# Windowed-attention stage of a Swin-style pipeline: four fully written-out engine programs replaced by a hardware loop of twelve steps

## The chip, the cores and the metric

The kernel runs on one core of a Trainium2 chip. The metric is the device time of one execution in microseconds. The core's engines each have their own instruction stream and meet only through semaphores: TensorE (PE; its weight loads are listed apart as PEld), VectorE (DVE), ScalarE (ACT), GpSimd (POOL) and SyncE (SP), which here only issues transfers.

## The reference

Four convolution or attention blocks run one after the other on a tensor of 2 x 192 x 112 x 112. The change touches the first half of the first block, attention in 8x8 windows:

```python
h = _layernorm(xw, ln1_g, ln1_b)
qkv = (h @ qkv_w).reshape(-1, N, 3, nh, hd)
q, k, v = (qkv[:, :, 0], qkv[:, :, 1], qkv[:, :, 2])
attn = jax.nn.softmax(jnp.einsum('bnhd,bmhd->bhnm', q, k) * scale, axis=-1)
o = jnp.einsum('bhnm,bmhd->bnhd', attn, v).reshape(-1, N, C)
a = o @ proj_w + proj_b + xw
```

with C = 192, 8 heads of 24, and 64 tokens in a window. After it come the MLP of that block, an edge filter with a 1x1 fusion, a depthwise 7x7 block with a 192-768-192 MLP and a global response norm, and a depthwise 13x13 sum of branches.

## The kernel before, in words

`build` calls the stages in order: `prepare`, `attention`, `mlp`, `sobel`, `depthwise` (7), `hidden`, `response_norm`, `project`, `depthwise` (13). Tokens are handled in blocks of two windows: 128 tokens on the partitions, NB = 196 blocks.

`attention` is a software pipeline. Each engine has a function `body(t)` that is called once per step t; a step does the norm's statistics of block t, the transposes of the pair t-2, t-1 (at even steps), V and half of Q and K of block t-3, the scores of t-5, the transposes of the probabilities of t-6, the product with V of t-7, the transposes of its result t-8, and the projection of t-9. So there are 196 + 9 steps. `Step` holds the number of the step as g * unroll + j, with g a Python 0 or a loop's register; `t.n` is that number and `t.buf(ring)` is j modulo the ring, so buffers are always chosen when the program is built.

PE's order within a step is: transposes (lines L537, L538, even steps only), projection (L546, L547), product with V (L557), transposes of the result (L567), transposes of the probabilities (L575), scores (L593), V (L603), Q and K (L611). Ahead of each group it waits for up to five semaphores (for example those at L586 and L588, ahead of the scores, and L545, L553 and L554, ahead of the projection and the product). DVE's step begins with the statistics (L410, L416) and ends with the maximum and the subtraction of the softmax (L447, L451), ACT's holds the exponential, and copies from PSUM (among them L479, whose output the next transposes and the scores' bank depend on). POOL computes the reciprocal standard deviation and the normalised blocks of a pair (L369, L373, L380).

SP's program is written out step by step, in both kernels. Its step j waits for the statistics of step j-3, loads block j of x, and, for j from 16 to 143, issues one of 128 transfers from DRAM to DRAM (`expand`) that widen the depthwise filters' taps for the later stages.

All the other stages use `run_steps(eng, count, unroll, head, lag, body)`: the first `head` steps are written out, then comes a hardware loop `Fori` whose body is `unroll` steps written out, then the `lag` steps of the tail. In `mlp` the loop's body is 14 pairs of blocks, in `hidden` 6, in `sobel` and `depthwise` a few steps. `attention` calls `unrolled` instead, which writes out every step; there every awaited number is a constant in the instruction. In a `Fori` body the awaited numbers depend on g, and are computed in registers by the engine's sequencer.

Of the kernel before, what the change touches and what calls it, by code (L numbers as in the profile page):

```python
# [26 lines left out]
NB = IMG * PER  # L27
# [63 lines left out]
def run_steps(eng, count, unroll, head, lag, body):  # L91
# [6 lines left out]
            body(Step(g, head + j, unroll))  # L98
    for j in range(count, count + lag):
        body(Step(0, j, unroll))  # L100


def unrolled(count, lag, body):

    for j in range(count + lag):
        body(Step(0, j, 2 * count))


def at_hand(eng, value):

    return value if isinstance(value, int) else eng.snap(eng.to_reg(value))


def view(ap, dims, shift=0):

    return bass.AP(ap.tensor, ap.offset + shift, [list(ap.ap[0])] + [list(d) for d in dims])
# [150 lines left out]
def attention(nc, a, d, X, PS, expanded, stack):  # L267
# [47 lines left out]
    q = {x: s.sem(x) for x in names}  # L315
    LOADS = 3 + 3 + 6 + 1 + 1
    READY = 4 + 4 * 2
    HEAD, LAG = 16, 9

    with nc.Block() as block:  # L320
        @block.sync
        def _(sp):
            w = a["L0_conv_qkv_w"]
            sp.wait_ge(q["cleared"], 1)
            for at_, (lo, hi), slot in (((0, 128), (0, 128), 0), ((0, 64), (128, 192), 1), ((64, 128), (128, 192), 1)):
                sp.dma_start(raw[at_[0]:at_[1], slot, 0:QK].rearrange("p (h e) -> p h e", e=32)[:, :, 0:HD],
                             w[lo:hi, 0:2 * C].rearrange("p (h e) -> p h e", e=HD)).then_inc(wloaded, 16)
                sp.dma_start(raw[at_[0]:at_[1], slot, QK:W], w[lo:hi, 2 * C:3 * C]).then_inc(wloaded, 16)
                for i, name in enumerate(("ln1_g", "ln1_b")):
                    sp.dma_start(gb[at_[0]:at_[1], i, slot:slot + 1], a["L0_conv_" + name][lo:hi].rearrange("(p o) -> p o", o=1)).then_inc(wloaded, 16)  # L330
            sp.dma_start(wp[0:CH, :, :], a["L0_conv_proj_w"].rearrange("(k p) n -> p k n", k=KC)).then_inc(wloaded, 16)
            sp.dma_start(pbrow[96:97, :], a["L0_conv_proj_b"].partition_broadcast(1)).then_inc(wloaded, 16)

            def body(t):
                freed = at_hand(sp, t.n - XR + 1)
                if t.reached(4):
                    sp.wait_ge(q["stats"], t.n - 3)
                if t.reached(XR):
                    sp.wait_ge(q["resid"], freed)
                sp.dma_start(x[:, t.buf(XR), :], d["x"][bass.ds(t.n, 1)].rearrange("o p c -> (o p) c")).then_inc(loaded[t.buf(4)], 16)  # L340

            for j in range(NB):
                body(Step(0, j, 2 * NB))
                if 0 <= j - HEAD < EXPANSIONS:
                    expand(sp, d, j - HEAD, expanded)

        @block.gpsimd
        def _(pool):
            nc.gpsimd.memset(p[:, :, :], 0.0).then_inc(q["cleared"], 1)
            nc.gpsimd.memset(mhalf[:, :], -0.5).then_inc(ready, 1)  # L350
            nc.gpsimd.memset(vbd[:, :, :, :, :, :], 0.0).then_inc(ready, 1)
            pool.wait_ge(q["cleared"], 1)
            pool.wait_ge(ready, 2)
            nc.gpsimd.memset(ot[96:97, :, 0, :], 1.0).then_inc(ready, 1)
            pool.wait_ge(ready, 3)
            nc.gpsimd.memset(ident[:, :], 0.0).then_inc(q["cleared"], 1)
            pool.wait_ge(q["cleared"], 2)
            nc.gpsimd.affine_select(out=ident[:, :], in_=ident[:, :], compare_op=ALU.not_equal, fill=1.0, base=0,
                                    pattern=[[-1, 128]], channel_multiplier=1).then_inc(ready, 1)

            def body(t):
                if t.j % 2 == 0 or not t.inside(NB):
                    return
                u = t.pair()
                both = slice(t.buf(4) - 1, t.buf(4) + 1)
                reached = at_hand(pool, t.n + 1)
                pool.wait_ge(ready, READY)
                pool.wait_ge(q["aggr"], reached)
                nc.gpsimd.tensor_scalar(ve[:, :], mv[:, both, 1], 1e-5, None, ALU.add).then_inc(q["var_ok"], 1)  # L369
                pool.wait_ge(q["var_ok"], u.n + 1)  # L370
                if t.reached(2):
                    pool.wait_ge(q["xn_ready"], t.n - 1)
                nc.gpsimd.tensor_tensor(rs[:, :], ve[:, :], mhalf[:, :], ALU.pow).then_inc(q["rstd"], 1)  # L373
                reached, freed = at_hand(pool, u.n + 1), at_hand(pool, u.n)
                pool.wait_ge(ready, READY)
                if u.reached(1):
                    pool.wait_ge(q["xt"], freed)
                pool.wait_ge(q["rstd"], reached)
                for i in range(2):
                    nc.gpsimd.tensor_scalar(xn[:, i, :], x[:, t.buf(XR) - 1 + i, :], mv[:, t.buf(4) - 1 + i, 0:1], rs[:, i:i + 1],  # L380
                                            ALU.subtract, ALU.mult).then_inc(q["xn_ready"], 1)
            unrolled(NB, 0, body)

        @block.vector
        def _(dve):
# [20 lines left out]
            def body(t):  # L406
# [37 lines left out]
                if b.inside(NB):  # L444
# [4 lines left out]
                    if b.reached(3):  # L449
                        dve.wait_ge(q["pt"], b.n - 2)  # L450
                    nc.vector.tensor_tensor(p[:, b.buf(3), :].rearrange("p (h e m) -> p h e m", h=4, e=2), s4,  # L451
                                            view(mx[:, b.buf(2), :], [[2, 4], [1, 2], [0, 64]]), ALU.subtract).then_inc(q["shifted"], 1)
            unrolled(NB, LAG, body)

        @block.scalar
        def _(act):
            act.wait_ge(q["weights"], 1)
            act.wait_ge(ready, READY)

            def body(t):  # L460
                b = t.back(6)
                if b.inside(NB):
                    act.wait_ge(q["shifted"], b.n + 1)
                    nc.scalar.activation(p[:, b.buf(3), :], p[:, b.buf(3), :], ACT.Exp, scale=float(HD) ** -0.5).then_inc(q["probs"], 1)
                b = t.back(2)
                if b.inside(NB) and b.j % 2 == 0:
                    u = b.pair()
                    act.wait_ge(q["xt"], u.n + 1)
                    if u.reached(2):
                        act.wait_ge(q["qk"], u.n * 2 - 2)  # L470
                        act.wait_ge(q["v"], u.n * 2 - 2)
                    nc.scalar.activation(ha[0][:, u.buf(2), :], psT[:, 0:256], ACT.Identity)
                    nc.scalar.activation(hb[0:64, u.buf(2), :], psT[0:64, 256:512], ACT.Identity).then_inc(q["h_high"], 1)
                b = t.back(8)
                if b.inside(NB):
                    act.wait_ge(q["ot"], b.n + 1)
                    if b.reached(2):
                        act.wait_ge(q["proj"], b.n - 1)
                    nc.scalar.activation(ot[0:CH, b.buf(2), :, :], psOT.rearrange("p (k n) -> p k n", k=KC), ACT.Identity).then_inc(q["ot_ready"], 1)  # L479
                b = t.back(6)  # L480
                if b.inside(NB) and b.j % 2 == 0:
                    act.wait_ge(q["pt"], b.n + 1)
                    if b.reached(2):
                        act.wait_ge(q["pv"], b.n - 1)
                    nc.scalar.activation(pt[:, b.buf(2), :, :].rearrange("p h n -> p (h n)"), psPT, ACT.Identity).then_inc(q["pt_ready"], 1)
                b = t.back(3)
                if b.inside(NB):
                    act.wait_ge(q["v"], b.n + 1)
                    if b.reached(4):
                        act.wait_ge(q["pv"], b.n - 3)  # L490
                    for w in range(2):
                        for e in range(2):
                            src = psV[64 * w:64 * w + 64, :].rearrange("p (e h c) -> p e h c", e=2, h=4)[:, e]
                            last = nc.scalar.activation(vbd[64 * e:64 * e + 64, b.buf(4), w, :, e, 0:HD], src, ACT.Identity)  # L494
                    last.then_inc(q["v_ready"], 1)
                    u, half = b.pair(), b.j % 2
                    act.wait_ge(q["qk"], u.n * 2 + half + 1)
                    if u.reached(2) and not half:
                        act.wait_ge(q["scores"], u.n * 2 - 2)
                    for i in range(2):  # L500
                        ch = 2 * half + i
                        nc.scalar.activation(qk[:, u.buf(2), ch, :], psQK[i], ACT.Identity, bias=qbias[:, ch:ch + 1]).then_inc(q["qk_ready"], 1)
            unrolled(NB, LAG, body)

        @block.tensor
        def _(pe):
# [22 lines left out]
            def body(t):  # L529
# [66 lines left out]
                if b.inside(NB):  # L596
# [13 lines left out]
                        for j, (hc, wc) in enumerate(parts):  # L610
                            last = nc.tensor.matmul(psQK[i], wc[:, ch * 128:ch * 128 + 128], hc, start=(j == 0), stop=(j == 4))  # L611
                    last.then_inc(q["qk"], 1)
            unrolled(NB, LAG, body)

# [930 lines left out]
```

## Time and profile before

| | us |
|---|---|
| three runs | 3891.36, 3891.83, 3895.3 |
| median | 3891.83 |
| the profiled execution: time | 3895.3 |
| the profiled execution: span | 3893.4 |
| attention stage: PE's first step begins at | 70.7 |
| attention stage: PE's last step ends at, about | 1069 |
| PE busy in the span | 3587.0 (92%) |
| DVE, ACT, POOL busy in the span | 2273.2, 1870.5, 1460.1 |
| mean granted TensorE clock | 0.971 |

Times in the rows are counted from the start of the span. "Busy" of PE is the union of its matmuls, whose ends are modelled. Register, branch and semaphore instructions are carried out by an engine's sequencer (PEldq, DVEq and so on in the views of one line); they are not counted as busy. "issue" as the releaser of a wait means that no semaphore explains it.

### The profile page before, as it was taken

Reading aid. Unit: us, or ns where it says so; the run is one execution under the profiler, and the core shown is the slowest. Engines: PE = TensorE matmul, PEld = TensorE weight load, DVE = VectorE, ACT = ScalarE, POOL = GpSimd, SP = SyncE. Lnnn points to the kernel's source line nnn. Section 1 sums busy time; section 2 is a strip of 40 time slices with the busy share of each in tenths; the row PEclk is TensorE's granted clock in tenths of the full one; section 3 lists DMA queues with packets and bytes.
Section 4 is the critical chain, followed back from the end, with each engine's and each line's share of the span. In section 5 each row is a group of like instructions: output and inputs, shape, how many; then the busy total and the mean of one; then the engine's idle time right before and its main releaser. Section 6 shows DMA issues by size and latency. Waiting matters only on the chain. (4 is left out here: it accounts for less than half of the span.)

```text
span 3893.4 us, 102381 instructions
## 1 busy us (share of the span) xinstructions
PE 3587.0 (92%) x32726; PEld 3444.6 (88%) x32726; DVE 2273.2 (58%) x5683; ACT 1870.5 (48%) x5600; POOL 1460.1 (38%) x2721
## 2 busy tenths in 40 slices
PE   2999999999979999999778869998999989999999
PEld 2888888888779999999768869997999989999999
DVE  2777666677645555655478964443999821114444
ACT  1666666666534444444334444443999800003444
POOL 2333232233134444444222225554444323335555
PEclk9999999999989999999888989998999999999999
DMA  2455677600011111111166655553777788887887
GB/s 71 152 193 193 223 264 263 222 23 23 11 30 45 51 44 51 49 45 51 55 180 194 197 166 150 149 148 84 195 197 199 199 242 250 253 252 246 268 266 223
DMA packets 439329, 595.38 MB, mean 153 GB/s; under 512 B 39186, under 2 KB 292884, under 8 KB 439060
## 3 DMA queue, kind: packets, MB, share of 16 engines
q1 hardware_dynamic: 413716, 572.31, 49.4%
q10 hardware_dynamic: 25344, 19.27, 1.6%
q8 instruction: 194, 3.18, 0.3%
q14 instruction: 75, 0.61, 0.1%
HBM read 432.71 MB, written 290.88 MB: 186 GB/s over the span
## 5 line engine op out<-in xcount | busy, mean ns | idle before, releaser
L1243 PE MATMUL PS<-dw_xc,dw_mats 128*128 128x182 f32 (+1 forms) x2304 | 554.7, 322 | 29.1 <-DVE dw_mats L1193 22.0
L1243 PE MATMUL PS<-dw_xs,dw_mats 128*128 128x182 f32 (+1 forms) x2304 | 553.7, 322 | 0.0
L1176 POOL COPY dw_xs<-X 64x168 f32 (+1 forms) x768 | 425.6, 554 | 302.2 <-PE PS L1243 240.5
L1243 PEld LDWEIGHTS PS<-dw_xc,dw_mats 128*128 128x128 f32 x2304 | 401.9, 190 | 29.7 <-issue 29.7
L910 PE MATMUL PS<-mlp_w,mlp_hid 128*128 128x192 f32 x2352 | 414.2, 326 | 0.5 <-ACT mlp_hid L763 0.5
L1243 PEld LDWEIGHTS PS<-dw_xs,dw_mats 128*128 128x128 f32 x2304 | 401.5, 190 | 0.0
L1474 PEld LDWEIGHTS PS<-gain,down_hid 128*128 128x128 f32 x2352 | 383.9, 191 | 4.3 <-DMA down_hid<-scratch_hid 4.3
L1474 PE MATMUL PS<-gain,down_hid 128*128 128x192 f32 x2352 | 384.1, 327 | 3.8 <-DMA down_hid<-scratch_hid 3.8
L1190 DVE COPY dw_xc<-X 128x196 f32 (+1 forms) x384 | 155.6, 405 | 393.5 <-PE PS L1243 383.8
L1207 ACT ACTIVATE dw_mats<-dw_raw 128x224 f32<-128x224 f32 (+1 forms) x384 | 163.7, 426 | 451.7 <-DMA dw_raw<-scratch_wide 421.4
L910 PEld LDWEIGHTS PS<-mlp_w,mlp_hid 128*128 128x128 f32 x2352 | 378.6, 190 | 0.8 <-ACT mlp_hid L763 0.8
L1115 PE MATMUL PS<-sobel_wf,sobel_edge 96*128 96x192 f32 (+1 forms) x1568 | 292.0, 352 | 89.1 <-DVE sobel_edge L1054 85.8
L1115 PEld LDWEIGHTS PS<-sobel_wf,sobel_edge 96*128 96x128 f32 (+1 forms) x1568 | 285.6, 208 | 95.5 <-issue 95.4
L494 ACT ACTIVATE att_vbd<-PS 64x96 f32<-64x96 f32 x784 | 195.2, 249 | 251.8 <-PE PS L603 245.0
L763 ACT ACTIVATE mlp_hid<-PS,mlp_b 128x256 f32<-128x256 f32 x588 | 247.0, 471 | 107.6 <-PE PS L754 107.6
L369 POOL TENSOR_SCALAR att_ve<-att_mv 128x2 f32<-128x2 f32 x98 | 22.5, 229 | 666.5 <-DVE att_mv L416 666.5
L867 DVE TENSOR_TENSOR mlp_x<-PS,X 128x192 f32<-128x192 f32 x196 | 70.2, 358 | 332.6 <-PE PS L910 325.2
L1462 DVE TENSOR_TENSOR X<-PS,down_x 128x192 f32 (+1 forms) x196 | 70.2, 358 | 317.9 <-PE PS L1474 313.1
L763 ACT ACTIVATE hid_hid<-PS,hid_b 128x256 f32<-128x256 f32 x588 | 236.9, 471 | 34.8 <-PE PS L754 34.8
L817 POOL COPY X<-mlp_x 128x192 f32 (+1 forms) x196 | 105.2, 537 | 319.6 <-DVE mlp_x L867 318.7
L1193 DVE COPY dw_mats<-dw_raw 128x224 f32<-128x224 f32 (+1 forms) x384 | 217.4, 566 | 4.0 <-DMA dw_raw<-scratch_wide 3.8
L1220 ACT ACTIVATE X<-PS,dw_brow 128x196 f32 (+1 forms) x192 | 115.8, 603 | 216.2 <-PE PS L1243 216.2
(220 smaller groups left out, 9741.5 us busy)
## 6 DMA issues: line engine op xcount, KB each, us to landing
scratch_wide<-scratch_taps SPq DMA_DIRECT2D x64, 1188.0 KB, 7.3
dw_raw<-scratch_wide SPq DMA_DIRECT2D x192, 396.0 KB, 4.1
scratch_hid<-hid_hid SPq DMA_DIRECT2D x196, 384.0 KB, 3.7
down_hid<-scratch_hid SPq DMA_DIRECT2D x196, 384.0 KB, 4.0
scratch_wide<-scratch_taps SPq DMA_DIRECT2D x64, 828.0 KB, 5.2
dw_raw<-scratch_wide SPq DMA_DIRECT2D x192, 276.0 KB, 2.8
sobel_xu<-scratch_u SPq DMA_DIRECT2D x56, 420.0 KB, 4.2
sobel_xv<-scratch_v SPq DMA_DIRECT2D x56, 420.0 KB, 4.8
```

The costliest lines, as they stand in the source:

```text
L494: last = nc.scalar.activation(vbd[64 * e:64 * e + 64, b.buf(4), w, :, e, 0:HD], src, ACT.Identity)
L763: last = nc.scalar.activation(hid[:, m, :], self.psU[i][:, e * 256:(e + 1) * 256], ACT.Gelu, bias=self.b1[:, m:m + 1])
L817: nc.gpsimd.tensor_copy(at(X, b.n), x1[:, b.buf(2), :]).then_inc(q["kept"], 1)
L910: last = nc.tensor.matmul(psD[i], hid[:, p.buf(2), m, i * 128:(i + 1) * 128], w2[:, m, :], start=(m == 0), stop=(m == MC - 1))
L1115: last = nc.tensor.matmul(psF(t, j), edge[0:rows, t.buf(2), e, j, :], wf[0:rows, e, :], start=(e == 0), stop=(e == 2 * KC - 1))
L1176: last = nc.gpsimd.tensor_copy(dst[:, :, h:h + BX - 1], src[:, :, 1 - h:BX - h])
L1190: nc.vector.tensor_copy(xc[:, b.buf(R)].rearrange("p i y x -> p (i y x)"), X[:, :, bass.ds(t.n, 1)].rearrange("p b o -> p (b o)"))\
L1193: nc.vector.tensor_copy(mats[:, b.buf(R), 0, held, :], toeplitz(b, 0)).then_inc(q["mats_a"], 1)
L1207: nc.scalar.activation(mats[:, b.buf(R), 1, held, :], toeplitz(b, 1), ACT.Identity).then_inc(q["mats_b"], 1)
L1220: nc.scalar.activation(dst, src, ACT.Identity, bias=brow[:, bass.ds(c.n, 1)]).then_inc(q["result"], 1)
L1243: last = nc.tensor.matmul(ps(b)[:, :, ylo:yhi, :], m, src[sh][:, :, ylo + oy:yhi + oy, :], start=(i == 0), stop=(i == 5))
L1474: last = nc.tensor.matmul(PS[:, b.buf(R), 0:C], hid[:, b.buf(R), m, :], gain2[:, img, m, :], start=(m == 0), stop=(m == MC - 1))
```

## The change

The function `unrolled` is removed, and POOL, DVE, ACT and PE of `attention` run their `body` through `run_steps` with head 16 and unroll U = 12: 16 steps written out, a loop of 15 rounds of 12 steps, and the same tail of 9 steps. 12 is a multiple of every ring of buffers in the stage. SP stays written out; its steps get unroll 12 instead of 392, which with g = 0 changes no number in them.

```diff
-def unrolled(count, lag, body):
-
-    for j in range(count + lag):
-        body(Step(0, j, 2 * count))
...
-    HEAD, LAG = 16, 9
+    HEAD, LAG, U = 16, 9, 12
...
             for j in range(NB):
-                body(Step(0, j, 2 * NB))
+                body(Step(0, j, U))
                 if 0 <= j - HEAD < EXPANSIONS:
...
-            unrolled(NB, 0, body)
+            run_steps(pool, NB, U, HEAD, 0, body)
...
-            unrolled(NB, LAG, body)
+            run_steps(dve, NB, U, HEAD, LAG, body)
...
-            unrolled(NB, LAG, body)
+            run_steps(act, NB, U, HEAD, LAG, body)
...
-            unrolled(NB, LAG, body)
+            run_steps(pe, NB, U, HEAD, LAG, body)
```

`run_steps` is not changed:

```python
def run_steps(eng, count, unroll, head, lag, body):
    assert (count - head) % unroll == 0
    for j in range(head):
        body(Step(0, j, unroll))
    with eng.Fori(0, (count - head) // unroll) as g:
        for j in range(unroll):
            body(Step(g, head + j, unroll))
    for j in range(count, count + lag):
        body(Step(0, j, unroll))
```

## Rows read from the trace of the kernel before

**Rows 1.** Busy time by stretch: attention, twice (loaded, quiet), then mlp.

```profile
core 0: us, PE busy (x) PEld busy (x) DVE busy (x) ACT busy (x) POOL busy (x), PEclk, DMA share, GB/s
90.00:400.00 310.00, 296.11 (x4703) 257.76 (x4700) 218.05 (x532) 205.91 (x595) 94.90 (x128) 1.00 0.53 177
400.00:780.00 380.00, 356.65 (x5583) 309.99 (x5581) 258.49 (x635) 246.10 (x710) 109.72 (x148) 1.00 0.73 243
820.00:1040.00 220.00, 211.00 (x3361) 184.16 (x3362) 154.46 (x376) 147.19 (x426) 65.24 (x88) 1.00 0.08 21
1110.00:1900.00 790.00, 783.45 (x5827) 776.85 (x5826) 452.29 (x1092) 371.52 (x1128) 336.96 (x748) 1.00 0.16 46
```

**Rows 2.** PE's waits in attention, 60 to 1060: total us, times, longest.

```profile
PE PS L593 <- ACT att_ot L479: 23.1, 98, 0.4
PE PS L593 <- issue: 21.0, 100, 0.9
...
PE PS L603 <- issue: 2.9, 2, 1.8
```

**Rows 3.** The loops' branches, lines L96: count, ns min/median/max; PE in mlp.

```profile
L96 PEldq COMPARE_BRANCH  x6: 83/3573/4041, 1299.7 to 1890.8; - x6
```

**Rows 4.** The same line for PE in sobel, then DVE in mlp.

```profile
L96 PEldq COMPARE_BRANCH  x12: 76/208/233, 2031.8 to 2301.7; - x12
```
```profile
L96 DVEq COMPARE_BRANCH  x6: 50/56/67, 1305.0 to 1896.1; - x6
```

**Rows 5.** PE's waits in mlp, 1110 to 1900.

```profile
PE PS L725 <- issue: 6.5, 5, 1.6
```

**Rows 6.** DMA queues in attention, 820 to 1040, and in mlp, 1110 to 1900.

```profile
q8 instruction: 28, 0.46, 0.8%
```
```profile
q8 instruction: 58, 0.95, 0.5%
```

**Rows 7.** DMA queues in mlp, 1299.7 to 1300.7, then 1300.8 to 1301.8.

```profile
q1 hardware_dynamic: 105, 0.31, 97.4%
```
```profile
q8 instruction: 1, 0.02, 5.9%
```

**Rows 8.** DMA queues, 717.2 to 721.2, then 721.2 to 722.2.

```profile
q1 hardware_dynamic: 427, 1.19, 92.1%
```
```profile
q8 instruction: 1, 0.02, 6.1%
```

**Rows 9.** PE in order of time around 723 (start us, us, instruction, idle before).

```profile
719.20 0.49 PE L547 MATMUL PS<-att_wp,att_ot 96*128 96x192 f32 x2
...
723.64 0.36 PE L603 MATMUL PS<-att_wa_hi,att_ha_hi 128*128 128x192 f32 x1 [1.84 <-issue]
...
727.46 0.84 PE L547 MATMUL PS<-att_wp,att_ot 96*128 96x192 f32 x2
...
732.52 0.49 PE L547 MATMUL PS<-att_wp,att_ot 96*128 96x192 f32 x2
```

**Rows 10.** Busy time in one short stretch behind that.

```profile
724.88:728.29 3.41, 3.41 (x17) 2.89 (x15) 0.00 (x0) 2.50 (x8) 0.00 (x0) 0.50 0.26 83
```

**Rows 11.** Line L535, PE's first wait of a step, in 199.5 to 201.

```profile
L535 PEldq EVENT_SEMAPHORE  x1: 51/51/51, 200.1 to 200.1; - x1
```

**Rows 12.** PE in order of time, the end of that step and the next one's start.

```profile
200.12 0.36 PE L603 MATMUL PS<-att_wa_hi,att_ha_hi 128*128 128x192 f32 x1
...
201.83 0.28 PE L611 MATMUL PS<-att_hb,att_wb_lo 128*128 128x256 f32 x1
201.95 0.27 PE L537 MATMUL PS<-att_ident,att_xn 128*128 128x128 f32 x1
```

**Rows 13.** DMA's busy tenths in 40 slices: 190.3 to 195.3, 551.3 to 556.3, 795.5 to 800.5.

```profile
DMA  5894998898899989989963100000101000004769
```
```profile
DMA  5798999999999999898899995323244597110000
```
```profile
DMA  0000000000000000000000000000000000016942
```

**Rows 14.** DVE in order of time, then lines L545, L553, L554 in 206 to 208.

```profile
206.16 0.69 DVE L451 TENSOR_TENSOR att_p<-PS,att_mx 128x512 f32<-128x512 f32 x1
```
```profile
L545 PEldq EVENT_SEMAPHORE  x1: 51/51/51, 206.9 to 206.9; - x1
```
```profile
L553 PEldq EVENT_SEMAPHORE  x1: 51/51/51, 207.0 to 207.0; - x1
```
```profile
L554 PEldq EVENT_SEMAPHORE  x1: 51/51/51, 207.1 to 207.1; - x1
```

## The prediction, made before the changed kernel was run

> **What bounds the kernel now.** I read the table of busy time by stretch first. In attention, PE is busy for 211.00 of 220 us, DVE for 154.46, ACT for 147.19 and POOL for 65.24 [rows 1]: PE sets the pace. A step has 75 matmuls (x3361 in 220 us is 44.8 steps), so it takes 4.91 us in the quiet stretch from 820 on, and 5.10 us in the stretch from 400 to 780 (x5583 is 74.4 steps), where SP's wide transfers keep the DMA engines at 0.73. PE's waits come second [rows 2]. Nearly all of them are the 0.2 us ahead of the scores (98 and 100 times), where PE waits for ACT's copy L479 or for its own sequencer. Beyond those, two stalls at L603, up to 1.8 us, have "issue" as their releaser: no semaphore explains them.
>
> They are late code. Queue q8 carries PE's instructions: 28 packets in 44.8 steps [rows 1, 6], or 0.63 a step. Before the L603 that starts at 723.64 with 1.84 us idle ahead of it [rows 9], the data queue had been at 92% from 717.2 to 721.2, with no q8 packet, and one came in the microsecond after 721.2 [rows 8]. So a code packet waits until the data traffic thins out, and PE runs on about 2.4 us after the packet's start. The last view is the loops' branches, because mlp already has a loop of the kind that attention is to get.
>
> **What a back edge costs.** The new loop has 15 rounds, so 14 taken branches on each engine. DVE's branch takes 56 ns in mlp, with a body of 14 pairs [rows 4], and DVE, ACT and POOL are idle for 30% of a step or more [rows 1], which hides it. I cost their branches at 0; without that cover they would be 14 x 0.056 = 0.8 us.
>
> PE's branch is another matter. With sobel's small body it takes 208 ns [rows 4], with mlp's large body a median of 3573 ns (the 83 ns is the last, not taken) [rows 3], and PE then stood idle 5 times, 6.5 us in all, 1.3 us each [rows 5]. The rest lay behind matmuls already queued. Which of the two will attention's body be like? In mlp, 790 us is 94.6 pairs (8.35 us each), and 58 packets give 8.6 a round of 14 pairs, one of which is the branch's own refetch; attention's 12 steps hold 12 x 0.63 = 7.5 packets, with more for the register instructions. It is a body of mlp's size, so I expect mlp's behaviour. The Trainium skill (Runtime: NRT & Kernel Launch, Instruction fetch mechanics) says that a taken branch to a target outside the fetched window stalls on a DMA fetch, and gives PE room for 2048 instructions. Mlp's round, counted from the code, is some 1850 instructions, so by that room PE's branch would be free and the sum below would lose its largest term. The trace disagrees, with 3573 ns, and decides.
>
> The 3573 ns split in two. At mlp's branch (1299.7) data traffic was at 97% until about 1300.7, and the q8 packet came in the next window [rows 7]: 1.1 us of waiting for the traffic, then 2.4 us from the packet's start until PE's sequencer runs on, the same 2.4 as at 721.2. In attention I place the branch at the end of an odd step, which is where PE's sequencer was at 200.1 (L535) [rows 11], 1.75 us before PE itself got there (L537 at 201.95) [rows 12]: those 1.75 us are the cover.
>
> - Four back edges (about 795 to 973) fall after the last wide transfer. DMA is idle at that phase of the step [rows 13]: 0.3 (request) + 2.4 + 0.3 (first instructions) - 1.75 = 1.25 us. 4 x 1.25 = 5 us.
> - Ten (about 190 to 735) fall beside the wide transfers. At 190.3 the branch's moment coincides with the start of such a transfer, and DMA stays busy for 2.8 us; at 551.3 for 3.0 us, with lighter traffic for 1.3 us after it (a slice is 0.125 us) [rows 13]. I take 2.8 us for the first five and 4.0 us for the other five: 2.8 + 2.4 + 0.3 - 1.75 = 3.75, and 4.95. Together 43.5 us. The bounds are 1.25 us each (the fetch goes ahead of the data) and 7 us each (the traffic never thins).
> - The clock. After the 1.84 us gap, the stretch 724.88 to 728.29 has the granted clock at 0.50, 1.2 instead of 2.4 GHz [rows 10]. The two steps from 719.20 to 732.52 took 13.32 us [rows 9], against 2 x 4.91 undisturbed: 3.5 us lost, of which 1.84 was the gap, so the slow clock cost 1.65 us. Mlp's gaps of 1.3 us left its clock at 1.00 [rows 1, 5]. So I charge 1.65 us to the ten long gaps (16.5 us) and nothing to the four short ones. Bounds: 0, and 1.65 for each of two such stretches.
>
> Back edges: 5 + 43.5 + 16.5 = 65 us.
>
> **What the loop's waits cost.** In the loop, awaited numbers sit in registers. PE's sequencer then has some register instructions in every step, as ACT, DVE and POOL have. Three of PE's in a row stand at 206.9, 207.0 and 207.1 (L545, L553, L554) [rows 14]: 0.1 us each from start to start. Most run ahead of PE and are covered, by up to the 1.75 us above. Two places have no cover. One is the wait ahead of the scores, where PE idles at each step already [rows 2]. The other is the odd steps' projection: DVE's L451 ends at 206.85 and L545 is through at 206.9 [rows 14], with PE's last queued matmul ending just then. One more sequencer instruction behind the releaser costs 0.1 us a step; 180 steps in the loop: 18 us. Bounds: 0 if all sums are done ahead of the wait, and three instructions or 54 us. I take 18, since the compiler can put sums on either side of the wait. Late behind PE are only the other engines, which have slack. DVE gets such instructions too; with 65.5 of 220 us idle [rows 1] they are covered, except on that same chain from scores to projection, which the bound contains.
>
> **What is saved, and what else.** DVE, ACT and POOL no longer fetch code inside the loop; nothing in PE's waits names them as late for that, so 0. PE fetches as before, and more instructions per step bring the packets closer together: in the loaded stretch, where a step already takes 0.19 us longer than in the quiet one, I add 5 us (0 to 20). SP's instructions, the transfers, the matmuls and the buffers are the same, nothing is moved past another queue, and all other stages are untouched.
>
> **The sum**, against the profiled execution of 3895.3 us (span 3893.4; median of the runs 3891.8): 65 + 18 + 5 = 88, so 3983; the median of the runs shown is 3.5 us lower, so I predict 3980.
>
> **The rivals.**
> - Cheap back edges: the branch's fetch overtakes the data traffic, and the gaps are too short to bring the clock down. 14 x 1.25 = 18 us, and up to 35 with the waits' arithmetic: 3905 to 3930. For it: mlp's branch began its packet 1.1 us after the branch beside full traffic. Against it: that traffic ended just then.
> - The arithmetic binds: three instructions behind each late wait, 54 us, with the back edges as forecast: 65 + 54 + 15 = 134, or 4026. For it: PE has waits of up to five semaphores ahead of the scores. Against: mlp keeps PE at 783.45 of 790 us with such waits [rows 1].
> - The other side, faster: attention's code stays at hand after the first round, as sobel's does. Then branches cost 208 ns under 1.75 us of cover, and PE's late code disappears: 74.4 x 0.19 = 14 us in the loaded stretch and 62.7 x 0.03 = 2 before it [rows 1], so 3875. It decides if the body is below the size at which code is kept; sobel's is, mlp's is not, and attention's 7.5 packets are at mlp's. This is also where the room that the Trainium skill gives PE (same page and section) would lead.
> - No change: kept code and the waits' arithmetic cancel, or everything is covered: 3885 to 3899.
>
> **How the numbers follow.** Forecast, between 3935 and 4015: 0.55. Cheap back edges, 0.2. Arithmetic or long traffic, above 4015: 0.15. Faster, 0.06. No change, 0.04. A measurement of this kernel tells about 0.2%, 8 us, from none. The range 3915 to 4050 holds the first three but for their ends. Slower gets 0.9.
>
> **What would show it.** PE's line L96 in attention has 15 branches, 14 of 2.7 us or more, six or more us beside the transfers. PE's waits show "issue" at L537 14 times, over 3 us for ten of them and near 1.2 us for four; PEclk falls to 0.5 behind the long ones. The quiet steps inside a round take 4.9 to 5.1 us. The prediction is wrong if L96 is at 0.2 us, if the gaps beside the transfers are no longer than the quiet ones, or if steps inside rounds take more than 5.2 us in the quiet stretch.

## The result and the profile after

The changed kernel takes 3985.53 us (median of four runs, 3978.23 to 3987.84), against 3891.84 us (3891.36 to 3895.3) for the kernel before on the same chip: the ratio is 1.0238, with a 95% interval of [1.0222, 1.0252]. It is slower by about 94 us. The forecast was 3980. Two of its terms were nearly right, three were far off, and the errors cancel; the sum below shows which.

The profiled execution took 3982.27 us, with a span of 3980.3 against 3893.4, so 86.9 us longer. Attention, from PE's first matmul to its last, lasts 1097.7 us (56.0 to 1153.7) instead of 1014.2 (55.2 to 1069.4). All the other stages keep their lengths within 3 us: mlp takes 848.2 us after 845.4. So the whole loss lies inside attention.

PE's waits in attention, 60 to 1160, then those before 860 and behind it (line numbers are now 6 lower: L531 was L537, L587 was L593, L597 was L603); total us, times, longest. They answer to [rows 2].

```profile
PE PS L531 <- issue: 52.9, 14, 6.2
PE PS L587 <- ACT att_ot L473: 27.3, 103, 0.4
PE PS L587 <- issue: 15.9, 82, 0.3
...
PE PS L597 <- issue: 0.5, 2, 0.2
```
```profile
PE PS L531 <- issue: 44.9, 10, 6.2
```
```profile
PE PS L531 <- issue: 8.0, 4, 2.3
```

The one new wait is at L531, the first matmul of a step, 14 times, and "issue" says that no semaphore explains it. The waits ahead of the scores (L587) are what they were, 43 us in all against 44.

The branches themselves, line L96 of PE in attention, up to 860 (beside the wide transfers) and after it (count, ns min/median/max). They answer to [rows 3].

```profile
L96 PEldq COMPARE_BRANCH  x10: 5442/5786/7658, 195.1 to 802.8; - x10
```
```profile
L96 PEldq COMPARE_BRANCH  x4: 3317/3468/3834, 870.8 to 1055.3; - x4
```

One back edge as an example: PE in order of time around the branch that starts at 461.4 and lasts 5780 ns (start us, us, instruction, idle before).

```profile
462.91 0.28 PE L605 MATMUL PS<-att_hb,att_wb_lo 128*128 128x256 f32 x1
467.48 0.45 PE L531 MATMUL PS<-att_ident,att_xn 128*128 128x128 f32 x1 [4.29 <-issue]
...
467.93 0.42 PE L531 MATMUL PS<-att_ident,att_xn 128*128 128x128 f32 x1
...
481.85 0.27 PE L531 MATMUL PS<-att_ident,att_xn 128*128 128x128 f32 x1
...
491.69 0.27 PE L531 MATMUL PS<-att_ident,att_xn 128*128 128x128 f32 x1
```

The sequencer meets the branch at 461.4, while PE still has 1.8 us of queued matmuls. Those end at 463.2, and PE then stands still until 467.48. The last three rows show a second loss: the pair of steps from 467.93 takes 13.92 us, the next pair 9.84. The first pair ran with a slow clock, as a stretch of 10.3 us shows (us, busy times, granted clock, DMA share, GB/s); this answers to [rows 10].

```profile
467.20:477.50 10.30, 10.02 (x81) 8.75 (x81) 3.50 (x9) 3.59 (x11) 1.82 (x3) 0.50 0.28 93
```

What the branch waits for is in the DMA queues of 461.4 to 463.0, 463.0 to 464.0 and 464.0 to 466.0 (packets, MB, share), which answer to [rows 7, 8].

```profile
q1 hardware_dynamic: 204, 0.45, 88.9%
```
```profile
q1 hardware_dynamic: 158, 0.33, 84.5%
q8 instruction: 1, 0.02, 8.0%
```
```profile
q1 hardware_dynamic: 32, 0.05, 8.5%
q8 instruction: 1, 0.02, 4.9%
```

Here is the same at a quiet branch, the one at 932.2 of 3317 ns, in 932.2 to 933.2 and 933.2 to 934.2.

```profile
q1 hardware_dynamic: 7, 0.00, 4.2%
```
```profile
q8 instruction: 1, 0.02, 6.0%
```

With the data queues empty, the code packet starts about 1.0 us behind the branch and PE's sequencer runs on 2.3 us later. Beside a wide transfer two code packets start while the sequencer stands at the branch: one 1.0 to 1.8 us behind it, with q1 at 85 to 90% in the example, and one 2.4 to 5.3 us behind it, at about the time when the traffic thins out; the sequencer runs on 2.4 to 3.0 us after the second. At the first five branches the second packet starts within 0.4 us of the first one's end, so these rows alone don't tell whether it waited for data or for the packet ahead of it. The last experiment below decides that. All 14 edges, from the trace (start of the branch, its length, PE's idle time, and the length of the stretch with the granted clock at 0.50 that follows, in us):

| branch | length | PE idle | slow clock |
|---|---|---|---|
| 195.1 | 5.44 | 3.97 | 3.4 |
| 260.3 | 5.52 | 4.03 | 10.2 |
| 328.1 | 5.73 | 4.24 | 10.2 |
| 396.3 | 5.45 | 3.96 | 3.4 |
| 461.4 | 5.78 | 4.29 | 10.2 |
| 530.0 | 7.66 | 6.17 | 6.8 |
| 597.9 | 5.79 | 4.30 | 10.2 |
| 666.3 | 6.22 | 4.74 | 10.2 |
| 734.6 | 6.12 | 4.63 | 10.2 |
| 802.8 | 6.06 | 4.58 | 10.2 |
| 870.8 | 3.40 | 1.86 | none |
| 932.2 | 3.32 | 1.81 | none |
| 993.5 | 3.54 | 2.03 | none |
| 1055.3 | 3.83 | 2.29 | 6.8 |

Last, busy time by stretch and the queues' packets over the whole span; they answer to [rows 1] and, for q8, to 194 packets in the profile page of before.

```profile
90.00:400.00 310.00, 281.49 (x4314) 244.76 (x4314) 199.93 (x488) 190.19 (x550) 85.71 (x116) 0.96 0.48 160
400.00:780.00 380.00, 338.51 (x5029) 294.76 (x5029) 232.59 (x570) 220.10 (x635) 97.54 (x132) 0.93 0.66 220
```
```profile
q8 instruction: 216, 3.54, 0.4%
```

PE does 5029 matmuls in 380 us where it did 5583, at a mean clock of 0.93. And the loop does not save code: q8 moves 22 packets more than before, so the body is fetched anew in every round.

### The profile page after: what moved, and what is told of

It is laid out like the page before. It is cut to its first block and busy times, and to the rows that moved or that the text cites. A ratio compares the mean times of both kernels' runs of the same rounds, so it can differ in the third digit from the quotient of the medians.

```text
span 3980.3 us, 104530 instructions
## 1 busy us (share of the span) xinstructions
PE 3620.6 (91%) x32726; PEld 3474.1 (87%) x32726; DVE 2272.0 (57%) x5683; ACT 1870.2 (47%) x5600; POOL 1454.7 (37%) x2721
## 3 DMA queue, kind: packets, MB, share of 16 engines
q8 instruction: 216, 3.54, 0.4%
## 5 line engine op out<-in xcount | busy, mean ns | idle before, releaser
L811 POOL COPY X<-mlp_x 128x192 f32 (+1 forms) x196 | 104.0, 531 | 309.7 <-DVE mlp_x L861 308.6
```

What stands on the lines that cost most here:

```text
L811: nc.gpsimd.tensor_copy(at(X, b.n), x1[:, b.buf(2), :]).then_inc(q["kept"], 1)
```

## The experiments

The theory after the result: the loss is PE's 14 back edges. Each fetches code, which waits behind the wide transfers, and the stop brings the clock down. The rivals: the awaited numbers computed in registers, the other engines' loops, and the place of the loop's edges in the code. Ratios are against the kernel before on the same chip, with a 95% interval where the execution was repeated.

**Registers without branches.** The loop has one round of 180 steps, so every awaited number is still in a register, and no branch is taken.

```diff
-    HEAD, LAG, U = 16, 9, 12
+    HEAD, LAG, U = 16, 9, 180
```

> The changed kernel with U = 180, so that the loop has one round: all awaited numbers still come from registers, but no branch back is taken. If the 94 us come from the 14 taken branches of PE (refetched code and the slow clock behind the gap), this runs at the time of the kernel before plus what the registers' sums cost. From the quiet rounds of the changed kernel, whose eleven steps between two branches take as long as before within 0.02 us a step, I expect 0 to 5 us for those: 3890 to 3900 us. My forecast's term of 18 us would give 3910. If the registers' sums were the main cost, it would stay above 3950. The late code in the stretch beside the wide transfers (14 us before) should be there again.

Measured: 3897.3 us, ratio 1.0008 [0.9998, 1.0018]. The same stretch as in [rows 1], attention in the quiet part:

```profile
820.00:1040.00 220.00, 210.89 (x3340) 184.09 (x3337) 154.25 (x376) 146.90 (x425) 65.02 (x88) 1.00 0.08 20
```

There were 3361 matmuls in the records before and 3340 now, but 12 quiet steps take the same 59.1 us within 0.1, from the start of one transpose to that of another. By the trace the register sums cost at most 0.01 us a step, 2 us over the loop; the interval of the ratio alone would allow up to 7 us. That the arithmetic binds is refuted, and the forecast's 18 us for it with it. The loss comes with the taken branches.

**A third of the branches.** U = 36 gives five rounds, four taken branches.

```diff
-    HEAD, LAG, U = 16, 9, 12
+    HEAD, LAG, U = 16, 9, 36
```

> The changed kernel with U = 36: 5 rounds, 4 taken branches instead of 14, at steps 52, 88, 124 (beside the wide transfers) and 160 (after them). If the cost goes with the taken branches, at 7 to 9 us for a loaded one and 2.5 us for a quiet one, it costs 24 to 30 us, and late code between the branches costs some of its 14 us again: 3915 to 3925 us. If the cost went with the number of looped steps (registers), it would be near 3985.

Measured: 3921.84 us, ratio 1.007 [1.0054, 1.0087]: 27 us, or 6.8 for each taken branch, near the changed kernel's 94 / 14 = 6.7. Both are means over loaded and quiet branches. PE also waits three times, 3.5 us in all, for DVE's L423 here: DVE's and ACT's bodies are three times as long too, 541 and 582 instructions in the trace. Line L96 of PE, then its wait:

```profile
L96 PEldq COMPARE_BRANCH  x5: 76/3751/6390, 312.3 to 1057.1; - x5
```
```profile
PE PS L531 <- issue: 13.6, 4, 4.9
```

Two branches beside the transfers took 6.0 and 6.4 us, and the one behind the last transfer 3.5. The branch at 312.3 took 3.8 though the transfers are still going on there: its code packet started 1.0 us behind it, in the pause between two of them. So it is the data queued at that moment that counts. The loss goes with the number of taken branches, and hardly with the size of the body once it is large.

**PE alone, and the others alone.** In the kernel before, only PE's program uses the loop; then only those of POOL, DVE and ACT.

```diff
-            unrolled(NB, LAG, body)
+            run_steps(pe, NB, U, HEAD, LAG, body)
```

> Only PE runs the loop of 12 steps; DVE, ACT and POOL stay written out. If PE's branches are the whole cost, this is the changed kernel's time, 3980 to 3990 us. If late waits of the other engines in their loops carry part of it, it is faster by that part. If their code, which is fetched again here beside PE's, makes PE's refetch later, it is a few us slower.

> DVE, ACT and POOL run the loop of 12 steps, PE stays written out. If their branches and register sums are covered, it is within 5 us of the kernel before: 3887 to 3897 us. If they stand on PE's path (for instance from the scores over DVE's L451 to the projection at odd steps), 0.1 us a step would give 3910.

Measured: PE alone 3985.31 us, ratio 1.0234 [1.0217, 1.0251], which is the whole loss; the others alone 3894.64 us, 1.0001 [0.9991, 1.0011]. The 0 for the other engines holds in the time. One thing differs in the trace: with PE alone looped, PE is late again at L603 between the edges (L597 of the changed kernel, 0.5 us).

```profile
PE PS L603 <- issue: 5.4, 10, 1.3
```

**The traffic moved away.** SP issues the 128 wide transfers in mlp instead of beside attention (SP's short loop of mlp is written out for it). This is done to the changed kernel, and to the kernel before as its control.

```diff
             for j in range(NB):
                 body(Step(0, j, U))
-                if 0 <= j - HEAD < EXPANSIONS:
-                    expand(sp, d, j - HEAD, expanded)
...
+                    for _ in range(4 if k else 1):
+                        if sent < EXPANSIONS:
+                            expand(sp, d, sent, expanded)
+                            sent += 1
```

> The changed kernel, with its 128 wide transfers issued in mlp (SP's program for mlp written out, one behind the first half of a strip and four behind the second) instead of in attention. If the data traffic makes PE's refetch late, and the long gap brings the clock down, then the ten back edges that cost 7 us each fall to the four quiet ones' 2 to 2.5 us: gaps of 1.8 to 2.3 us, 14 x 2.3 = 32 us. So this is 50 to 60 us below the changed kernel, 3920 to 3935, unless mlp's own back edges or its stores lose to the traffic that it gets. If traffic has no part in it, it stays near 3985.

> The kernel before, with the same move of the wide transfers into mlp. It shows what PE's late code costs in the written-out form: by the steps' times 14 to 16 us beside the transfers. If that is right and mlp hides the traffic, attention is 14 to 16 us shorter: 3876 to 3882 us. The difference to the run before it in this list is then the price of 14 back edges without traffic, forecast by my 1.25 us each at 18 us, and by the four quiet ones of the changed kernel at 26 to 35 us.

Measured: the changed kernel 3939.77 us, ratio 1.0118 [1.0101, 1.0135]; the kernel before 3895.96 us, 1.0006 [0.9995, 1.0018]. In attention of the changed kernel, line L96 of PE, its wait ahead of a step (L529 here), and a stretch with its granted clock:

```profile
L96 PEldq COMPARE_BRANCH  x15: 83/3344/3862, 195.7 to 1057.0; - x15
```
```profile
PE PS L529 <- issue: 26.7, 14, 2.3
```
```profile
400.00:700.00 300.00, 277.49 (x4410) 240.83 (x4409) 203.38 (x498) 192.71 (x555) 88.08 (x120) 1.00 0.08 22
```

Without traffic all 14 branches are of the quiet kind, 1.9 us idle each instead of 4.5, and none of them is followed by a slow clock. Attention shrinks from 1097.7 to 1035.8 us. Of these 62 us, 44.9 + 8.0 - 26.7 = 26 are idle time, and the rest, some 36 us, is mostly the clock. Against the control's attention (1003.0 us) it is 33 us longer, 2.3 us for each quiet branch: 1.9 idle, and 0.4 in the steps around it. So the wait for code behind data, and the slow clock behind the long stop, are shown as causes and not only seen together.

Both times lie above what was expected, because time saved in attention came back in mlp, whose five branches now lie beside the transfers. In the control, mlp grew from 845.4 to 860.6 us; its line L96, and PE's wait:

```profile
L96 PEldq COMPARE_BRANCH  x6: 82/5648/6146, 1291.9 to 1896.6; - x6
```
```profile
PE PS L723 <- issue: 16.5, 5, 3.7
```

The median branch went from 3573 ns [rows 3] to 5648, and the idle time from 6.5 us [rows 5] to 16.5. The same traffic makes the same branch dear in another stage.

**The branches of mlp removed too.** To the kernel before with the moved transfers, mlp's loop becomes one round.

```diff
-    U, HEAD, LAG = 14, 14, 7
+    U, HEAD, LAG = 84, 14, 7
```

> As the last one, and mlp's loop has one round of 84 pairs, so that its five taken branches are gone too. They cost PE 6.5 us of idle time. If they are the same effect, this is 6 to 8 us below the last one, 3868 to 3874 us, and faster than the kernel before by 0.5%. If late code in mlp beside the moved transfers takes it back, the two are equal.

Measured: 3880.3 us, ratio 0.9959 [0.9944, 0.9973], above the 3868 to 3874 expected but 16 us faster than the kernel before. No wait with "issue" is left at mlp's L723. Attention takes 1000.4 us, mlp 838.9. The stretch of attention that was loaded before [rows 1]:

```profile
400.00:780.00 380.00, 363.98 (x5788) 317.58 (x5791) 268.04 (x656) 253.36 (x734) 113.95 (x154) 1.00 0.09 22
```

PE does 5788 matmuls where it did 5583: late code had cost the kernel before (5788 - 5583) / 15.3 a microsecond = 13 us there. In the other traces in which attention is written out beside the transfers, the pairs of steps from 76 to 147 exceed their undisturbed 9.84 us by 7 to 13 us in all (before: 13), so the size varies from one execution to the next.

**The same without the move.** Only mlp's loop is changed, the transfers stay beside attention.

> The kernel before, with the mlp loop written out as one round of 84 pairs, so that TensorE takes no branch there; the wide transfers stay beside attention. Branch theory: each of the five quiet branches of mlp costs about 1.3 us (PE's idle before its L725, 6.5 us over five), so 6 to 8 us go: about 3885. Rival, that the time of e7_calm_flat came from where its transfers went: the branches alone give nothing, 3890 to 3892. Attention should be as before, within 1 us, its late code too (about 14 us over the rounds at steps 76 to 135).

Measured: 3889.14 us, ratio 0.9987 [0.9978, 0.9996]: 5 us of gain on the ratio, 1.6 to 8.6 by its interval. In the trace mlp takes 835.0 us instead of 845.4. The pairs in which PE's branches fell had taken 9.6 to 10.1 us instead of 8.3, so that each quiet branch of mlp cost 1.3 to 1.8 us, 7.4 in all. The other 3 us are ordinary pairs, which took 8.30 or 8.35 us by stretches before and take 8.30 throughout here; why is not shown, and other stages gave back 3 to 4 us in this execution. The gain of the experiment ahead is thus the sum of two: quiet branches gone, and no data traffic beside straight-on code in attention.

**Where is code kept?** Hidden's loop has six pairs in its body, and PE's branch took 208 ns there in the kernel before:

```profile
L96 PEldq COMPARE_BRANCH  x15: 76/208/215, 2764.0 to 3097.1; - x15
```

With 18 pairs it has three times the code.

```diff
-    U, HEAD, LAG = 6, 8, 5
+    U, HEAD, LAG = 18, 8, 5
```

> The kernel before with hidden's loop at 18 pairs a round instead of 6. By the code's count PE's body grows from some 430 to some 1320 instructions, between sobel's and mlp's. PE's taken branches there last 208 ns before. If code is kept up to nearly PE's whole room, they stay at 208 ns; if only a small window is kept, they rise to 2.5 to 4 us, four times. Time: within 5 us of the kernel before in either case.

Measured: 3914.59 us, one execution, some 20 us slower, where at most 5 had been expected. PE's L96 in hidden, DVE's L96, and DVE's waits:

```profile
L96 PEldq COMPARE_BRANCH  x5: 76/208/215, 2810.2 to 3116.8; - x5
```
```profile
L96 DVEq COMPARE_BRANCH  x5: 59/72/72, 2812.2 to 3118.6; - x5
```
```profile
DVE hid_xn L712 <- issue: 14.1, 5, 3.6
```

PE's branch stayed at 208 ns with a body of some 1320 instructions. Attention's body is some 1940 in the trace (1905 without the register instructions) and mlp's some 1850, and both are fetched anew. So the size up to which PE keeps a loop's code lies between 1320 and 1850 instructions. But DVE now stopped four times, for 3.6 us at most: its body had passed its own limit, between 357 instructions (mlp's, free) and 491 as the trace lists them (this one; 72 of them are reads of the accumulator). DVE's branch record says 72 ns all the same; the loss shows only ahead of the next instruction:

```profile
2813.49 0.08 DVE L1315 DVE_READ_ACCUMULATOR hid_squares<-hid_hid 128x1 f32 x1
2816.94 0.67 DVE L712 TENSOR_SCALAR hid_xn<-X,hid_mv,hid_rs 128x192 f32 x2 [3.37 <-issue]
```

Hidden took 429.3 us instead of 408.3. DVE is busy there for over 90% of the time in the kernel before, so it has little to hide a stop behind: PE stood still four times for 3.3 to 3.4 us, and each time its clock was at 0.50 for 3.4 or 6.8 us afterwards. Without a run between the two sizes the limits are known only as far as these bounds.

**The edges elsewhere in the code.** 28 steps are written out ahead of the loop instead of 16: 13 taken branches, and the body begins and ends 1905 instructions later. SP still begins its transfers at step 16.

```diff
-    HEAD, LAG, U = 16, 9, 12
+    HEAD, LAG, U = 28, 9, 12
```

> The changed kernel with 28 steps written out ahead of the loop instead of 16: 14 rounds and 13 taken branches, the body of a round the same, but its start and end moved by 1905 instructions against the packets of 256 in which the code comes. Traffic theory: each loaded branch goes on costing 5.4 to 6.2 us more than nothing as in the changed kernel, since its code packet waits behind data; one round fewer gives 7 us: about 3978. Rival, that the wait is for a packet of straight-on code that was already asked for when the branch was taken: with the edges elsewhere in the packets the loaded branches get about 1 us shorter, about 3965.

Measured: 3978.12 us, ratio 1.0217 [1.0201, 1.0233]. PE's wait at L531 over attention, then over its quiet part, and line L96 in the quiet part:

```profile
PE PS L531 <- issue: 51.1, 13, 4.8
```
```profile
PE PS L531 <- issue: 11.3, 4, 3.6
```
```profile
L96 PEldq COMPARE_BRANCH  x4: 3312/4376/5015, 856.8 to 1047.3; - x4
```

The loaded branch at 515.5 lasts 5981 ns. The queues of 515.5 to 518.5 and of 518.5 to 519.5 are:

```profile
q1 hardware_dynamic: 351, 1.02, 97.7%
```
```profile
q1 hardware_dynamic: 70, 0.18, 56.5%
q8 instruction: 1, 0.02, 8.2%
```

At each of the nine loaded branches a single code packet starts, 2.6 to 3.6 us behind the branch, and none stands ahead of it. They cost 39.8 / 9 = 4.4 us idle each, as in the changed kernel (4.5), so they wait for data traffic and not for the packet that happens to stand ahead. The rival is refuted where it was aimed at. But it is not empty: two of the four quiet branches now idle for 3.5 and 3.6 us instead of 1.8 to 2.3. At these two the trace has two q8 packets that start within 0.4 us of each other, each taking 1.8 to 2.1 us instead of the usual 0.95, and PE runs on after both are through. Their data queues were empty. Why these two edges get two packets at once and the others do not stays open.

## Why the prediction came out near, and which of its steps failed

- **Which kind of branch: right.** 14 taken branches on L96, all above 3.3 us, ten beside the transfers; the body behaves as mlp's and not as sobel's. "Faster" and "no change" fail with it.
- **Ten loaded edges, 43.5 us forecast: 44.9 measured.** The total is right, its split is not. Forecast were five at 3.75 and five at 4.95. The first five took 3.96 to 4.29; the others 4.30 to 4.74 and one 6.17. The loaded edges reach to 803 and not to 735, because the round itself had become 7 us longer (67.5 instead of 60.5) and the transfers stretched with it.
- **Four quiet edges, 5 us: 8.0 measured**, 1.8 to 2.3 us each and not 1.25. The request took 1.0 us and not 0.3, so the term "0.3 (request)" was mis-sized; mlp's branch with its 1.1 us had been read as waiting for traffic, and most of that was the request itself.
- **The clock, 16.5 us: about 37.** This is the step that failed most. The forecast took one slow stretch of 3.4 us behind each long gap, from the single example of before [rows 10]. Seven of the ten were followed by 10.2 us, one by 6.8, and two by 3.4, and the last quiet one, with a gap of 2.29, by 6.8: 92 us in all. The pair of steps at 467.93 lost 13.92 - 9.84 = 4.1 us in a slow stretch of 10.2, or 0.40 us for each slow microsecond, and 92 x 0.40 = 37 us, an estimate. The other six pairs behind such a stretch lost about as much, 4.1 to 4.4 us. The forecast's upper bound, 33 us, was still too low.
- **Register sums, 18 us: 0 to 2.** The one further sequencer instruction of 0.1 us behind each late wait did not appear; the loop of one round showed it. What the quiet rounds do lose beyond the gap, 0.3 to 0.6 us, comes with the branch (0.4 us each where there is no traffic, 6 us over 14).
- **More late code, +5 us: a gain instead, of some 14.** Late code between the edges went away: L603's 2.9 us [rows 2] became 0.5 at L597. From the transposes of one pair of steps to those of the next, an undisturbed pair takes 9.84 us; the kernel before exceeds that by 15.4 us in all from the end of the written-out head to the tail, the changed one by some 2 in the pairs not touched by a branch. Why the code is on time inside a round that began with a refetch is not shown. PE's loop alone does not bring it about: with only PE looped some 13 us of late code stay, with only the others looped some 10, in one trace of each.
- **The other engines, 0: right** for the time, as running them alone shows. That late code goes only when they are looped beside PE is a part of their effect that the forecast did not have, and the times of the two kernels (3985.31 and 3985.53) do not show it as a gain.

The sum as measured, for attention: 44.9 + 8.0 idle, 37 clock, 6 around the branches, 0.5 in the steps ahead of the loop and in the tail, less 14 of late code, is 82 us; attention's end moved by 84.3 (1069.4 to 1153.7). By the steps' distances, a loaded edge cost 8.4 us (6.0 to 9.5), three quiet ones 2.2 to 2.4 and the last 5.4, which is 97 us for the fourteen before the late code is taken off. The 0.5 is 3.8 us more up to the first projection (98.7 to 102.4; the runs of the other kernels spread from 98.6 to 104.0 there) less 3.3 us in the tail, where the kernel before had 13.7 us of slow clock and this one 3.4. The remaining 2.6 of the 86.9 lie behind it. The forecast's 88 was close by luck: 18 us of register sums and 5 of late code that did not come, and 14 of late code saved that it did not foresee, stood against 20 us of clock, 6 around the branches and 4 of idle time more than forecast. The back edges alone were forecast at 65 us and cost 97.

Of the rivals, "cheap back edges" needed the fetch to overtake the data; the packets that the sequencer ran on started only 2.4 to 5.3 us behind the loaded branches. With the data gone the edges were cheap, 2.3 us each and 33 in all. The Trainium skill (Runtime: NRT & Kernel Launch, Instruction fetch mechanics) has a taken branch outside the fetched window stall on a DMA fetch, and the traces agree: 3.3 us at least, with a q8 packet each time. It gives PE room for 2048 instructions; a loop's body that would fit in it is not kept for that here: bodies of some 1850 and 1940 instructions were fetched anew, one of some 1320 was kept. The same section calls a straight-on crossing of a 16 KiB boundary mostly hidden; that holds here without traffic and not with it, where the kernel before lost 13 us. It also says that kernels prefer full unrolling where possible, which is borne out where bodies are large: one round in mlp gave 0.9987.

## What to carry to other kernels

A hardware loop is free only while its body is small enough to stay with the engine; look at the loop's branch line in a stage that already has a body of that size (208 ns or 3.5 us), and at the idle time ahead of the next instruction, on each engine by itself. If it is above the size, every taken branch is paid for, and far more when large data transfers run beside it: 2.3 us quiet and 8.4 us beside them here, with the slow clock behind it. Then choose one of three: a smaller body, a written-out one, or transfers moved beside code that does not branch; and price a stop of PE by the clock behind it as well as by its own length.

## What was not expected of the hardware

- A stop of 4 to 4.7 us was followed by 3.4 to 10.2 us at a granted clock of 0.50, nearly as dear as the stop (4.1 us for 10.2). Of 24 quiet stops of 1.7 to 2.3 us (four here, four with PE alone looped, two with U = 36, 14 without traffic) three were followed by a slow stretch: behind 2.29 us for 6.8, behind 2.28 for 3.4, and, six us later, behind 1.97 for 3.4. A stop of 2.34 was not, nor, in mlp with the transfers moved there, one of 3.74. What decides between these is open.
- Code already written out in a straight line is late too beside heavy data traffic: 13 us of 380 in the kernel before, 7 to 13 from one trace to another.
- DVE's branch record stays at 72 ns when its code has to be fetched; 3.4 us of idle time stand only ahead of the next instruction. PE's branch record holds the wait itself.
- Moving 128 transfers out of attention changed nothing by itself (1.0006): it gave back in mlp's five branches what attention gained. With those branches gone the two changes together were worth 16 us (0.9959).
